# Two slots of a decoder's attention planner issued as one round, with the part-array products together

## The chip, the cores and the metric

One core of one Trainium2 chip runs the whole kernel. The metric is the device time of that core in microseconds; 632.32 us is the median of three runs of the kernel before (630.81 to 632.76).

## The reference, cut to what matters

Two decoder layers over x of shape (8 batches, 128 tokens, 128 channels) and a context of 77 tokens per batch, all float32. Each layer is self-attention, cross-attention and a feed-forward part, each followed by a residual sum and a layer norm.

```python
# layer 0, self-attention: 16 heads of 8 + 32 columns (the 32 are shared by q and k)
attn = softmax(einsum('bqhd,bkhd->bhqk', q * scale, k))
out = einsum('bhqk,bkhd->bqhd', attn, v) @ Wo + bo
# layer 0 and 1, cross-attention: 16 heads of 64, keys and values from the context
out = softmax(q k^T * 64**-0.5) @ v @ Wo
# layer 1, self-attention: 16 heads of 8; the probabilities only weigh the token's own value
att = softmax(einsum('blhd,bmhd->blmh', q, k) * scale, axis=2)
opt = einsum('blmh,blhd->blhd', att, v)
```

Layer 0's feed-forward part is a mixture of 8 experts with capacity, layer 1's a mixture of 16 small experts with two picked. Both are untouched by the change.

## The kernel before, in words

**Units.** The attention of a layer is cut into 64 units of four heads of one batch: 32 of self-attention ("a", `a3.1` is batch 3, group 1) and 32 of cross-attention ("x"). `unit_slots` (L116) puts them in order: `LEAD` (L113) units a first (12 in layer 0, 10 in layer 1), then x and a in turn, then the x units that are left. Unit n is scored in slot n.

**The life of a unit.** TensorE scores it into one of two PSUM banks (`pe_unit_scores`, L459). VectorE takes the negated maximum (L917). ScalarE takes the exponentials into a ring of four buffers (L782). For x, VectorE sums and inverts (L930, L933; in slot n+1, behind that slot's maximum) and GpSimd (POOL) scales the probabilities (L1318; in slot n+2). TensorE flips the four heads (transposes against the identity, `pe_unit_flip`, L485, matmuls of L496; in slot n+3, `FLIP_LAG`). The flipped heads are copied out of PSUM to probs_t: by ScalarE (L789) for a of layer 0 and x of layer 1, by VectorE (L924) for x of layer 0. TensorE multiplies with the values (`pe_unit_values`, L503; in slot n+4, `VALUE_LAG`) and ScalarE copies the result (L797, or L805 for a whole batch of a). In layer 1 the units a have no flip and no values; VectorE only sums them (L938).

**Shapes on TensorE.** All products go through one helper, so their line is L430; they are told apart by their tiles. Scores x (g_x, xt_x), flips, and all jobs but a few use the whole array. Scores a of layer 0 (k_a, q_a) contract over 40 rows that begin at row 0 or 64, those of layer 1 over 8 rows at 0, 32, 64 or 96. Values x (probs_t, v_x) write 64 output partitions at 0 or 64, values a (probs_t, v_a) 32 at 0, 32, 64 or 96. A float32 product shows as two passes (x8 for four heads).

**Jobs.** The rest of the attention is jobs, given to slots by `plan` (L162): xa and xx (transpose of the input, one pass), qa, ka (four blocks of queries or keys each; two each per batch in layer 0, one in layer 1), va (values), ba and ta (turning the result back, four and one transposes), ya and yx (output products, two and sixteen passes). Context jobs (m, g, v) fill slots at the beginning and end of layer 0. `pe_job` (L568) runs them through two PSUM banks. From these, DVE makes y and its statistics, and POOL norms: `gp_after_a`, `gp_norm_a`, `gp_after_x`, `gp_norm_x`, `gp_take` (L1296 to L1364). In layer 1 `gp_after_x` is seven POOL instructions (L1291 to L1354).

**Order.** Every engine walks the slots in the same order, each with its own part, and each engine's queue is in program order. TensorE does in each slot (L628 to L636): scores, flip, values, jobs. VectorE: maximum, copy of a flip if it is its own, sum of the unit of the slot before, jobs, statistics. ScalarE: copy of a flip, exponentials, jobs, copy of values. POOL: scaling, then norms and takes.

Of the kernel before, what the change touches and what calls it, by code (L numbers as in the profile page):

```python
# [1 line left out]

# [13 lines left out]
BATCHES = 8  # L16
# [4 lines left out]
GROUPS = HEADS // GROUP  # L21
# [25 lines left out]
FLIP_LAG = 3  # L47
VALUE_LAG = 4
# [64 lines left out]
LEAD = (12, 10)  # L113


def unit_slots(layer):  # L116
# [8 lines left out]
    slots = [Slot() for _ in range(len(units) + VALUE_LAG + 6)]  # L125
    turn, sides = 0, {"s": 0, "v": 0}
    for u in units:
        slots[u.nth].scored = u
        slots[u.nth + 1].summed = u
        if u.kind == "x":  # L130
            slots[u.nth + 2].scaled.append(u)
        if u.kind == "x" or not LAYERS[layer]["own_values"]:
# [4 lines left out]
            slots[u.nth + FLIP_LAG].flipped = u  # L137
            slots[u.nth + VALUE_LAG].valued = u
# [23 lines left out]
def plan(layer):  # L162
# [7 lines left out]
    for k in range(BATCHES):  # L170
# [6 lines left out]
        if not layer:  # L177
# [6 lines left out]
            put(jobs, last + VALUE_LAG + 1, "ba", k)  # L184
            out = last + (VALUE_LAG + 2 if k in (0, BATCHES - 1) else VALUE_LAG + 3)
# [15 lines left out]
        end = slot_of(layer, "x", k, 3) + VALUE_LAG + 1  # L201
# [71 lines left out]
ALL_SLOTS = [lay_slots(0)]  # L273
NORM_JOBS = [new_job(name, 1, 1, "s") for name in WHILE_NORM]
SENT_JOBS = [new_job(name, 1, 1, "s") for name in WHILE_SENT]
ALL_SLOTS.append(lay_slots(1))
# [4 lines left out]
def decoder(nc, x, ctx_t, consts, attn, cross, null_v, w1, w2, ffn, out):  # L281
    stack = ExitStack()
    with stack:
# [123 lines left out]
        def signals(prefix, names):  # L407
# [3 lines left out]
        PER_LAYER = """scores maxed probs summed summed_a inverted scaled flipped flip_out_v flip_out_s values rsum gathered_a mixed cur_a cur_x  # L411
            biased based st_a st_x mv_a mv_x normed_x gp_a gp_x weigh st_s mv_s st_z mv_z ya2 gp_z gp_s gp_n y_sum weighed"""
        sig = [signals(f"layer{n}", PER_LAYER) for n in range(2)]
# [89 lines left out]
        def pe_unit_values(pe, layer, s, u):  # L503
# [19 lines left out]
            last.then_inc(s["values"], 1)  # L523
# [97 lines left out]
        def pe_layer(pe, layer):  # L621
# [170 lines left out]
        def act_unit_mixed(act, layer, s, u):  # L792

            act.wait_ge(s["values"], u.turn + 1)
# [5 lines left out]
        def act_gather_a(act, layer, s, u):  # L800

            act.wait_ge(s["values"], u.turn + 1)
# [29 lines left out]
        def act_layer(act, layer):  # L832
            s = sig[layer]
            for slot in ALL_SLOTS[layer]:
                if slot.flipped and slot.flipped.side == "s":
                    act_unit_flip_out(act, layer, s, slot.flipped)
                if slot.scored:
                    act_unit_exp(act, layer, s, slot.scored)
                for j in slot.jobs:
                    act_job(act, layer, s, j)  # L840
# [787 lines left out]
```

## Time and profile before

| | before |
|---|---|
| median of three runs | 632.32 us (630.81 to 632.76) |
| profiled execution, its own time | 629.73 us |
| its span | 627.9 us |
| mean granted TensorE clock | 0.881 |
| TensorE busy | 537.3 us, 86% |
| VectorE, ScalarE, GpSimd busy | 308.4, 287.5, 206.6 us |

Durations are read from one profiled execution, whose own time is 629.73 us. A granted clock of 1.00 stands for 2.4 GHz and 0.50 for 1.2 GHz. A row of a timeline gives start, duration, engine and line, tiles written and read, how many instructions are merged, and, in brackets, idle time ahead of them with what ended it ("issue": nothing that the profile shows). PE is TensorE's matmul side, PEld its weight loads, DVE VectorE, ACT ScalarE. A matmul's duration contains its way through the array, so starts, not durations, tell the pace.

### The profile page before, as it was taken

To read this page: it belongs to the slowest core of one execution; us is meant where nothing else is said; L and a number is where in the kernel's file an instruction comes from. 1 tells how busy PE (TensorE), PEld (TensorE's weight loads), DVE (VectorE), ACT (ScalarE), POOL (GpSimd) and SP (SyncE) were. 2 spreads that over 40 slices of the span, in tenths; PEclk is the share of its full clock that TensorE was granted. 3 is DMA by queue.
4 is the path that set the end of the run, shared out by engine and by line. 5 is a ranking of instruction groups with operands and counts; after the bars stand their busy time and mean duration, and the time that the engine had idled before them with its cause. 6 is when DMAs were issued, how large, how long until landed. Compare 5 with 4: busy or idle time off the path is not lost. (4 is left out here: it accounts for less than half of the span.)

```text
span 627.9 us, 10338 instructions
## 1 busy us (share of the span) xinstructions
PE 537.3 (86%) x3348; PEld 386.9 (62%) x3348; DVE 308.4 (49%) x881; ACT 287.5 (46%) x939; POOL 206.6 (33%) x384
## 2 busy tenths in 40 slices
PE   4999889999999999889832877989889868789994
PEld 4866555777778776454832766668667636547663
DVE  1333334645645666230215463665555743168882
ACT  2545445666666643236200453665565754223330
POOL 2000011323313443032016013463563674434443
PEclk9699999999999999979985665797697987889997
DMA  8900000000000000002541000000000000000000
GB/s 317 336 2 0 1 2 0 3 1 1 1 2 1 1 2 2 1 9 68 154 139 25 0 2 0 2 1 2 1 2 1 2 1 1 0 1 9 7 5 13
DMA packets 12208, 17.53 MB, mean 28 GB/s; under 512 B 897, under 2 KB 9729, under 8 KB 11777
## 3 DMA queue, kind: packets, MB, share of 16 engines
q1 hardware_dynamic: 11650, 15.89, 7.5%
q0 software_dynamic: 512, 1.05, 0.6%
q8 instruction: 26, 0.43, 0.3%
q14 instruction: 20, 0.16, 0.1%
HBM read 14.58 MB, written 2.36 MB: 27 GB/s over the span
## 5 line engine op out<-in xcount | busy, mean ns | idle before, releaser
L782 ACT ACTIVATE probs<-bank,negmax 128x128 f32<-128x128 f32 (+2 forms) x512 | 135.4, 351 | 69.9 <-DVE negmax L917 69.1
L917 DVE TENSOR_REDUCE negmax<-bank 128x4 f32<-128x512 f32 (+2 forms) x128 | 73.8, 577 | 93.6 <-PE bank L430 93.2
L1318 POOL TENSOR_TENSOR probs<-probs,xinv 128x308 f32<-128x308 f32 (+1 forms) x64 | 44.9, 704 | 126.2 <-DVE xinv L933 125.8
L430 PE MATMUL bank<-k_a,q_a 40*128 40x128 f32 (+1 forms) x512 | 82.9, 313 | 3.3 <-ACT probs L782 2.3
L430 PEld LDWEIGHTS bank<-k_a,q_a 40*128 40x128 f32 (+1 forms) x512 | 70.2, 213 | 17.6 <-issue 9.9
L430 PE MATMUL bank<-xt_a,attn_sb 128*128 128x128 f32 x384 | 65.0, 329 | 6.0 <-DMA attn_sb<-attn 3.7
L496 PE MATMUL bank<-const_sb,probs 128*128 128x128 f32 (+2 forms) x384 | 64.2, 293 | 4.1 <-POOL probs L1318 4.0
L430 PEld LDWEIGHTS bank<-xt_a,attn_sb 128*128 128x128 f32 x384 | 59.1, 237 | 11.7 <-issue 5.7
L789 ACT COPY probs_t<-bank 128x512 f32<-128x512 f32 (+1 forms) x64 | 37.6, 587 | 53.4 <-PE bank L496 53.4
L496 PEld LDWEIGHTS bank<-const_sb,probs 128*128 128x128 f32 (+2 forms) x384 | 44.7, 141 | 21.3 <-POOL probs L1318 6.1
L430 PE MATMUL bank<-g_x,xt_x 128*128 128x308 f32 (+1 forms) x128 | 52.6, 497 | 3.2 <-ACT xt_x L819 1.7
L430 PE MATMUL bank<-probs_t,v_x 77*64 77x128 f32 (+1 forms) x512 | 47.1, 310 | 2.8 <-ACT mixt_x L797 1.9
L430 PE MATMUL bank<-ctx_all,ffn_sb 128*128 128x308 f32 x128 | 44.2, 462 | 4.2 <-ACT k_a L828 1.7
L430 PEld LDWEIGHTS bank<-probs_t,v_x 77*64 77x64 f32 (+1 forms) x512 | 30.1, 150 | 24.5 <-issue 19.5
L828 ACT ACTIVATE k_a<-bank,kb_scaled 128x128 f32<-128x128 f32 x96 | 27.4, 369 | 25.0 <-PE bank L430 24.3
L430 PE MATMUL bank<-cross_sb,mixt_x 128*128 128x128 f32 x256 | 35.3, 295 | 2.1 <-ACT mixt_x L797 2.1
L430 PE MATMUL bank<-ffn_sb,xt_a 128*128 128x512 f32 (+2 forms) x96 | 35.8, 524 | 1.1 <-ACT xt_a L884 1.1
L430 PEld LDWEIGHTS bank<-cross_sb,mixt_x 128*128 128x128 f32 x256 | 32.4, 206 | 6.0 <-issue 5.8
L1281 POOL TENSOR_TENSOR rstd<-ve,minus_half 128x1 f32<-128x1 f32 x56 | 31.8, 568 | 10.3 <-POOL ve L1280 10.3
L430 PEld LDWEIGHTS bank<-ctx_all,ffn_sb 128*128 128x128 f32 x128 | 21.1, 194 | 22.2 <-ACT g_x L560 7.8
L430 PE MATMUL bank<-cross_sb,ctx_all 128*77 128x512 f32 x64 | 32.8, 649 | 1.3 <-ACT k_a L828 1.1
L560 ACT ACTIVATE g_x<-bank 128x308 f32<-128x308 f32 x40 | 17.2, 431 | 30.7 <-PE bank L430 30.0
(184 smaller groups left out, 752.6 us busy)
## 6 DMA issues: line engine op xcount, KB each, us to landing
cross_sb<-cross SPq DMA_DIRECT2D x2, 2113.5 KB, 14.5
w_sb<-w SPq DMA_DIRECT2D x16, 256.0 KB, 4.9
ffn_sb<-ffn SPq DMA_DIRECT2D x1, 1672.0 KB, 8.1
attn_sb<-attn SPq DMA_DIRECT2D x2, 512.0 KB, 6.1
attn_sb<-attn SPq DMA_DIRECT2D x1, 772.0 KB, 19.1
slots_dram<-hidden SPq DMA_DIRECT2D x1, 640.0 KB, 19.3
outs_dram<-slot_out SPq DMA_DIRECT2D x2, 320.0 KB, 4.3
out<-cur_x SPq DMA_DIRECT2D x8, 64.0 KB, 1.5
```

What stands on the lines that cost most here:

```text
L430: return nc.tensor.matmul(out_ap, lhs, rhs, start=first, stop=last)
L496: last = nc.tensor.transpose(flip_ps[u.turn % 2][0:keys, i * P:(i + 1) * P], probs[:, u.ring, i, 0:keys], ident)
L560: return nc.scalar.mul(to, part, X_SCALE)
L782: last = nc.scalar.activation(probs[:, u.ring, i, 0:keys], scores[:, i, :], ACT.Exp, bias=negmax[:, u.par, i:i + 1])
L789: nc.scalar.copy(probs_t[0:keys, turned, :, :], flip_ps[turned][0:keys, :].rearrange("p (h t) -> p h t", h=GROUP))\
L828: last = nc.scalar.activation(k_a[:, first + i, :], ps[:, i * P:(i + 1) * P], ACT.Identity, scale=cfg["scale"], bias=kb_scaled[:, 4 * n + ...
L917: nc.vector.tensor_reduce(negmax[:, u.par, :], scores_of(layer, u), axis=AX_X, op=ALU.max, negate=True)\
L1281: step(gp.tensor_tensor(rstd[:], ve[:], minus_half[:], ALU.pow))
L1318: gp.tensor_tensor(part, part, xinv[:, u.ring, :].unsqueeze(2).to_broadcast([P, GROUP, keys_of(layer, u)]), ALU.mult)\
```

## The change

From slot `LEAD` on, as long as x and a alternate (slots 12 to 51 in both layers), the x slot and the a slot behind it are one round. TensorE's order in a round is: scores x, flip of an x, the x slot's jobs, values x, values a, scores a, flip of an a, the a slot's jobs. Outside of rounds a slot is now scores, flip, jobs, values. The lags change with it: x is scaled in slot n+1 (before n+2), flipped in slot n+2 (before n+3) and multiplied with its values in the same slot as its flip (before one later); a is flipped in n+2 and valued in the middle of the round after that (n+4). `LEAD` of layer 1 goes from 10 to 12. The planner's slots for yx and its norms move a slot earlier with the values (yx from the second a slot of a batch's pattern to the first), and in layer 1 some jobs with the new lead.

```diff
-FLIP_LAG = 3
-VALUE_LAG = 4
...
-LEAD = (12, 10)
+LEAD = (12, 12)
+def paired(layer, at):
+    return LEAD[layer] <= at < LEAD[layer] + 2 * (BATCHES * GROUPS - LEAD[layer])
+def flip_slot(layer, u):
+    late = not paired(layer, u.nth + 1) and u.nth >= LEAD[layer]
+    return u.nth + (3 if late and (u.kind == "a" or not paired(layer, u.nth)) else 2)
+def value_slot(layer, u):
+    if u.kind == "x":
+        return flip_slot(layer, u)
+    ends = LEAD[layer] - 1 <= u.nth and paired(layer, u.nth + 1)
+    return u.nth + (4 if ends else 3)
...
-            slots[u.nth + 2].scaled.append(u)
+            slots[u.nth + 1].scaled.append(u)
...
-            slots[u.nth + FLIP_LAG].flipped = u
-            slots[u.nth + VALUE_LAG].valued = u
+            slots[flip_slot(layer, u)].flipped = u
+            slots[value_slot(layer, u)].valued = u
...
-        end = slot_of(layer, "x", k, 3) + VALUE_LAG + 1
+        end = value_slot(layer, next(u for u in UNITS[layer] if (u.kind, u.batch, u.group) == ("x", k, 3))) + 1
...
-            for slot in ALL_SLOTS[layer]:
-                if slot.scored:
-                    pe_unit_scores(pe, layer, s, slot.scored)
-                if slot.flipped:
-                    pe_unit_flip(pe, layer, s, slot.flipped)
-                if slot.valued:
-                    pe_unit_values(pe, layer, s, slot.valued)
-                for j in slot.jobs:
+            for slots in ALL_ROUNDS[layer]:
+                x, a = slots[0], slots[-1]
+                if x is a:
+                    if x.scored:
+                        pe_unit_scores(pe, layer, s, x.scored)
+                    if x.flipped:
+                        pe_unit_flip(pe, layer, s, x.flipped)
+                    for j in x.jobs:
+                        pe_job(pe, layer, s, j)
+                    if x.valued:
+                        pe_unit_values(pe, layer, s, x.valued)
+                    continue
+
+                pe_unit_scores(pe, layer, s, x.scored)
+                if x.flipped:
+                    pe_unit_flip(pe, layer, s, x.flipped)
+                for j in x.jobs:
+                    pe_job(pe, layer, s, j)
+                for slot in slots:
+                    if slot.valued:
+                        pe_unit_values(pe, layer, s, slot.valued)
+                pe_unit_scores(pe, layer, s, a.scored)
+                if a.flipped:
+                    pe_unit_flip(pe, layer, s, a.flipped)
+                for j in a.jobs:
                     pe_job(pe, layer, s, j)
```

ScalarE does in a round: flip copy of the x slot, exponentials x, the x slot's jobs, copies of values, exponentials a, flip copy of the a slot, its jobs. VectorE keeps its order but does the sum of slot a (which is that of x) ahead of the a slot's jobs, and the jobs of slot x ahead of its sum:

```diff
+            for slots in ALL_ROUNDS[layer]:
+                for slot in slots:
+                    if slot.scored:
+                        dve_unit_max(dve, layer, s, slot.scored)
+                    if slot.flipped and slot.flipped.side == "v":
+                        dve_unit_flip_out(dve, layer, s, slot.flipped)
+                    if slot is slots[0]:
+                        for j in slot.jobs:
+                            dve_job(dve, layer, s, j)
+                        sums(slot)
+                    else:
+                        sums(slot)
+                        for j in slot.jobs:
+                            dve_job(dve, layer, s, j)
```

POOL walks the slots one by one as before. The semaphore `values` is split into one for x and one for a.

## Rows read from the trace of the kernel before

**Rows 1.** The page, busy time, share of the span and instructions of each engine.

```profile
PE 537.3 (86%) x3348; PEld 386.9 (62%) x3348; DVE 308.4 (49%) x881; ACT 287.5 (46%) x939; POOL 206.6 (33%) x384
```

**Rows 2.** Totals by stretch: length, busy PE, PEld, DVE, ACT, POOL, clock, DMA share, GB/s.

```profile
105.73:206.54 100.81, 99.01 (x857) 77.60 (x856) 57.07 (x140) 65.16 (x227) 31.41 (x56) 1.00 0.01 1
380.85:496.27 115.42, 105.30 (x634) 78.92 (x634) 69.12 (x201) 67.80 (x243) 57.96 (x118) 0.80 0.00 1
433.93:457.35 23.42, 21.36 (x128) 15.97 (x128) 13.39 (x40) 13.20 (x47) 12.25 (x26) 0.78 0.00 1
430.90:444.60 13.70, 11.96 (x92) 9.14 (x88) 8.93 (x26) 9.17 (x33) 8.23 (x18) 1.00 0.01 2
444.60:454.80 10.20, 9.88 (x43) 7.13 (x44) 5.31 (x15) 4.51 (x19) 4.25 (x10) 0.50 0.00 0
```

**Rows 3.** TensorE's waits, the longest of 100 to 210 us, then of 380 to 500.

```profile
PE bank L582 <- DVE y_x L1021: 1.1, 3, 0.4
...
PE bank L585 <- POOL cur_x L1294: 8.0, 2, 6.6
```

**Rows 4.** Timeline of TensorE, one steady round of layer 0.

```profile
157.31 1.16 PE L430 MATMUL bank<-k_a,q_a 40*128 40x128 f32 x8
158.40 0.66 PE L496 MATMUL bank<-const_sb,probs 128*77 128x128 f32 x4
158.99 0.43 PE L430 MATMUL bank<-probs_t,v_a 128*32 128x128 f32 x8
159.35 1.16 PE L430 MATMUL bank<-xt_a,attn_sb 128*128 128x128 f32 x8
160.34 0.69 PE L430 MATMUL bank<-g_x,xt_x 128*128 128x308 f32 x2
160.86 0.60 PE L496 MATMUL bank<-const_sb,probs 128*128 128x128 f32 x4
161.39 0.66 PE L430 MATMUL bank<-probs_t,v_x 77*64 77x128 f32 x8
161.98 0.33 PE L606 MATMUL bank<-const_sb,mix_a 128*128 128x128 f32 x1
```

**Rows 5.** Timeline of weight loads, into and out of values a.

```profile
164.81 0.16 PEld L430 LDWEIGHTS bank<-probs_t,v_a 128*32 128x32 f32 x8 [0.16 <-issue]
165.17 0.30 PEld L430 LDWEIGHTS bank<-attn_sb,mixt_a 128*128 128x128 f32 x2 [0.20 <-issue]
```

**Rows 6.** Timeline of layer 1 at clock 0.50.

```profile
446.56 1.12 PE L430 MATMUL bank<-probs_t,v_x 78*64 78x128 f32 x8
447.61 1.78 PEld L430 LDWEIGHTS bank<-k_a,q_a 8*128 8x128 f32 x8 [0.33 <-issue]
447.61 2.07 PE L430 MATMUL bank<-k_a,q_a 8*128 8x128 f32 x8
449.72 0.69 DVE L917 TENSOR_REDUCE negmax<-bank 128x4 f32<-128x512 f32 x1 [1.98 <-PE bank L430]
```

**Rows 7.** Timeline of layer 0, VectorE and POOL behind the scores of 157.31.

```profile
158.51 0.69 DVE L917 TENSOR_REDUCE negmax<-bank 128x4 f32<-128x512 f32 x1 [0.50 <-PE bank L430]
159.11 0.68 DVE L924 COPY probs_t<-bank 77x512 f32<-77x512 f32 x1
159.71 0.46 DVE L930 TENSOR_REDUCE xsum<-probs 128x4 f32<-128x308 f32 x1
160.57 0.70 POOL L1318 TENSOR_TENSOR probs<-probs,xinv 128x308 f32<-128x308 f32 x1 [2.84 <-DVE xinv L933]
```

**Rows 8.** Timeline of TensorE, two cross slots without jobs.

```profile
210.54 0.79 PE L430 MATMUL bank<-g_x,xt_x 128*128 128x308 f32 x2
...
212.05 0.79 PE L430 MATMUL bank<-g_x,xt_x 128*128 128x308 f32 x2
```

**Rows 9.** Timeline of POOL, first and last of the seven instructions of a cross norm.

```profile
460.91 0.34 POOL L1291 TENSOR_SCALAR r<-mv_z,rinv_z 128x1 f32<-128x1 f32 x1 [1.84 <-DVE mv_z L966]
...
464.94 0.45 POOL L1354 TENSOR_TENSOR y_x<-z,xres 128x128 f32<-128x128 f32 x1 [0.18 <-POOL z L1353]
```

More of the change, by code:

```diff
@@ L1 @@
 from contextlib import ExitStack
+from itertools import chain
 import numpy as np
@@ L270, in lay_slots, with rounds_of @@
     return [start, *slots]
-ALL_SLOTS = [lay_slots(0)]
+def rounds_of(layer):
+    slots = lay_slots(layer)
+    rounds = [[slots[0]]]
+    for at, slot in enumerate(slots[1:]):
+        if paired(layer, at) and (at - LEAD[layer]) % 2:
+            rounds[-1].append(slot)
+        else:
+            rounds.append([slot])
+    return rounds
+ALL_ROUNDS = [rounds_of(0)]
 NORM_JOBS = [new_job(name, 1, 1, "s") for name in WHILE_NORM]
 SENT_JOBS = [new_job(name, 1, 1, "s") for name in WHILE_SENT]
-ALL_SLOTS.append(lay_slots(1))
+ALL_ROUNDS.append(rounds_of(1))
 OF_NAME = {(j.layer, j.name, j.batch): j for j in JOBS if j.name[0] not in "mg" and (j.name[0] != "v" or j.name == "va")}
@@ L409, in signals @@
             return {name: sem(f"{prefix}_{name}") for name in names.split()}
-        PER_LAYER = """scores maxed probs summed summed_a inverted scaled flipped flip_out_v flip_out_s values rsum gathered_a mixed cur_a cur_x
-            biased based st_a st_x mv_a mv_x normed_x gp_a gp_x weigh st_s mv_s st_z mv_z ya2 gp_z gp_s gp_n y_sum weighed"""
-        sig = [signals(f"layer{n}", PER_LAYER) for n in range(2)]
+        PER_LAYER = """scores maxed probs summed inverted scaled flipped flip_out_v flip_out_s values_x mixed cur_a cur_x
+            biased based st_a st_x mv_a mv_x normed_x gp_a gp_x"""
+        OWN = (" values_a rsum gathered_a", " summed_a weigh weighed st_s mv_s st_z mv_z ya2 gp_z gp_s gp_n y_sum")
+        sig = [signals(f"layer{n}", PER_LAYER + OWN[n]) for n in range(2)]
         job, evicted = sem("job"), {"s": sem("evicted_s"), "v": sem("evicted_v")}
@@ L833, in act_layer @@
             s = sig[layer]
[L834 to L839, printed above, removed]
-                    act_job(act, layer, s, j)
-                if slot.valued and slot.valued.kind == "x":
-                    act_unit_mixed(act, layer, s, slot.valued)
-                elif slot.valued and slot.valued.group == GROUPS - 1:
-                    act_gather_a(act, layer, s, slot.valued)
+            for slots in ALL_ROUNDS[layer]:
+                x, a = slots[0], slots[-1]
+                if x.flipped and x.flipped.side == "s":
+                    act_unit_flip_out(act, layer, s, x.flipped)
+                if x.scored:
+                    act_unit_exp(act, layer, s, x.scored)
+                for j in x.jobs:
+                    act_job(act, layer, s, j)
+                for slot in slots:
+                    if slot.valued and slot.valued.kind == "x":
+                        act_unit_mixed(act, layer, s, slot.valued)
+                    elif slot.valued and slot.valued.group == GROUPS - 1:
+                        act_gather_a(act, layer, s, slot.valued)
+                if x is not a:
+                    act_unit_exp(act, layer, s, a.scored)
+                    if a.flipped and a.flipped.side == "s":
+                        act_unit_flip_out(act, layer, s, a.flipped)
+                    for j in a.jobs:
+                        act_job(act, layer, s, j)
         def act_experts(act):
@@ L1367, in gp_layer @@
             s = sig[layer]
-            for slot in ALL_SLOTS[layer]:
+            for slot in chain.from_iterable(ALL_ROUNDS[layer]):
                 for u in slot.scaled:
```

40 lines of the change are left out of this document (18 added, 22 removed).

## The prediction

> **What bounds the kernel now.** I read the page's first part (shares of busy time) first: TensorE is busy 86% of the span, no other engine over half [rows 1]. The totals by stretch then give each stage [rows 2]. From 105.73 to 206.54 us (layer 0, 18 rounds of one cross and one self-attention slot, 5.60 us each) TensorE is busy 99.01 of 100.81 us at full clock, and the largest of its waits in all that time sums to 1.1 us [rows 3]. So layer 0 is bound by TensorE's own work. Layer 1 is not: from 380.85 to 496.27 us the granted clock averages 0.80, stretches at 2.4 GHz (1.00) alternating with some at 1.2 GHz (0.50). Of one batch (433.93 to 457.35 us, 23.42 us, clock 0.78) 44% is at 1.2 GHz. And TensorE waited 8.0 us for cur_x there, 6.6 in one piece [rows 2, 3].
>
> The steady round of layer 0 [rows 4] shows what each piece costs from start to start of the next: scores of a self-attention unit (call it a) 1.09, flip of a cross unit (x) 0.59, values a 0.36, four blocks of queries 0.99, scores x 0.52, flip a 0.53, values x 0.59.
>
> **What the change saves.** In [rows 5] the weight loads of values a begin after 0.16 us of idle, those after them after 0.20, though nothing is waited for. The idle is there where full-array products meet ones on a part. The queries job, eight passes with a switch ahead of it, takes 0.99; scores a, eight passes with a switch on both sides, takes 1.09. So a pass is 0.11, the wait at a switch 0.1, and the first weight load after it, which nothing covers, another 0.1 (less for 32 columns). I price a switch at 0.15 to 0.2. A layer-0 round has six: into and out of values x, scores a, values a. Afterwards: into values x, to values a, to scores a, out, which is four if each boundary costs. Is the boundary of two partial shapes free? At half clock layer 1 goes from values x (64 columns) straight to scores a (8 rows), and the idle is 0.33 us [rows 6]: not free. The pair values x, values a does not stand in this trace, bounds 0 and 0.14. I take 0.12, as it is like the others. So two switches go: 0.36 us a round, 7.2 us in 20 rounds, if TensorE stays the bound. The Trainium skill ("TensorEngine Tiling (Array Packing)", Key Properties) says that changing the tiling mode, not just the tile, drains the engine; by that rule all three inner boundaries cost, and were they free the saving on paper would be 0.7 a round. The trace agrees with the rule in [rows 6]. In the lead-in of layer 0 values a now touch the next scores a, one switch less in some ten slots: -1.5 us. In layer 1, where a has no flip or values, a round goes from four switches to three.
>
> **What it adds: two waits on a short lead.** (1) Unit x scored in round r is now flipped at the head of round r+1, not after its scores a. But VectorE sums x only after the maximum of a, so the path runs: scores a start at S, end S+1.16; maximum from S+1.20, and the next VectorE instruction can start 0.60 later, as the copy does after the maximum in [rows 7]; then sums to the end of the scaling, 159.71 to 161.27, 1.56; so the flip starts at S+3.41 at best (0.05 for the signal). TensorE reaches it after scores a 1.09, flip a 0.50, jobs, scores x 0.52: S+2.11+Ja, Ja being the jobs of the a slot. Now the lead is a whole round longer and [rows 3] show no such wait. (2) Values x stand in the same round as the flip. From flip start F: flip ends F+0.60, VectorE's copy 0.68, so values at F+1.38; TensorE has 0.44 of flips and the x slot's jobs Jx to fill this. Behind that wait in TensorE's queue stand values a, scores a, flip a and all jobs of the a slot, and behind these ScalarE's exponentials of a.
> Together they close a ring: 3.41 + 1.38 + values x 0.59 + values a 0.36 = 5.74 us a round, however little work there is. Work decides only if it is longer. A batch's jobs (0.11 us a pass or transpose, two passes to a product of 128 columns) lie in its four pairs of slots, x slot / a slot, as: va 0.22 / yx+qa 2.64; ka 0.88 / xx+xa 0.22; ba 0.44 / qa 0.88; ta+ka 0.99 / ya 0.22. The round with yx: 2.11+2.64+1.41+0.95 = 7.11. The one into Jx 0.99: 5.88. The others 5.74. Batch 24.47. From 105.73 to 206.54 us, 18 rounds: 4x7.11 + 4x5.88 + 10x5.74 = 109.4 against 100.81: **+8.6 us**, and the heavy first round -0.4. Work that could have averaged out (5.25 a round now without the two switches) does not, because the long round cannot lend to the short ones.
>
> **Layer 0's tail** (x alone, slots 52 on): flip and values in one slot, with max of the new x ahead of the copy. A slot without jobs now takes 1.51 [rows 8]; it becomes 0.52 + 1.38 + 0.59 = 2.5. Slots with about 0.9 of jobs or more hide it (the g products do). Four to five slots are bare, three half covered: +4 us. Layer 0 in all: 8.6 - 0.4 + 4 - 1.5 = **+10.7 us**.
>
> **Layer 1.** LEAD 12 places scores of a2.2 and a2.3, qa and ka ahead of the wait for cur_x: at 1.2 GHz 2.07 us for each scores [rows 6] and as much for each job, 7.6 in all, into the 6.6 us of waiting [rows 3]. Two rounds fewer then remain between x0.0 and a7.3, so they need not start earlier: about 383 us for the first. The ring has no values a: 3.41 + 1.38 + 0.59 = 5.4. POOL adds to it: after_x (460.91 to 465.39 us, 4.5 us [rows 9]) and a take (two more instructions, some 0.9) stand in the x slot ahead of the scaling. They begin about 1.5 after yx, so the scaled unit is there 7.6 after the round's first product, where the ring wants it at 0.52 + 1.38 + 0.59 + 3.41 = 5.9: +2 us a batch, 23.6 at full clock. At 1.2 GHz [rows 6]: max starts S+2.11, the scaling ends 0.60 + 1.56 later, F = S+4.3; flips at half pace and the copy make about 1.8, values 1.05 (446.56 to 447.61): 7.15; with yx 9.5, with queries 8, and 33 a batch with POOL's part. Which clock? Now 44% of a batch is at 1.2 GHz; it fell at 444.60 after a stretch in which TensorE was busy 11.96 of 13.70 us [rows 2]. The new rounds have gaps of 1.7 and 0.7 us in every 5.3. Bounds: none at 1.2 GHz, or all. I take one half, near the present row: 28.3 a batch, 7.1 a round; twelve rounds so, seven lighter at 6.3: 129 us, a7.3 at 512 instead of 496.27: **+16**. Bounds -3 and +39. In the tail behind it the bare slots grow by the same 1 us, but partly inside POOL's chains, which stay: **+4** (0 to +10).
>
> **Costs nothing:** the split of the semaphore values, fewer signals, the rounds' order on POOL (each queue's own order, apart from the places named), ScalarE's a-flip after its exponentials (0.58 us, not wanted before the next middle). SP and its DMAs are not moved. Later parts (experts, last layer) start later by the sum and are otherwise the same.
>
> **Sum.** 10.7 + 16 + 4 = 30.7 us on the profiled execution's 629.73, 660; the median of the runs shown is 632.32, 2.6 above it, so 663.
>
> **Rivals.** *Layer 0 loses its clock too* (B): its rounds get gaps of 1.08 and up to 0.94 us where they had none; a stretch at 1.2 GHz lasted 10.20 us in [rows 2]; it does 5.1 us of full-clock work where the ring would have done 8.8, so costs about 4. Once a batch, five times: +20, 683. For: layer 1's clock falls where TensorE has gaps. Against: layer 0's round still works over 85% of the time. *Layer 1 keeps the clock* (C): its rounds take 23.6 a batch, the term is -3, and only layer 0 and the tails pay: 644. For: rounds have an even beat; against: more idle than now. *The other side, faster* (D): TensorE stays the bound in layer 0 because the scaling is ready when the engine comes to it. It decides in the round with ya alone: S+2.33 against S+3.41. If the path from scores a to scaled probabilities took 2.3 rather than 3.4, all 0.36 x 20 and 1.5 and layer 1's 0.15 x 20 and 6.6 came in: -18, 614. Against: every part of the path has its row. *The switches are not saved at all* because the inner ones all drain is part of the forecast; should values x to values a be free, only the long rounds gain, under 1 us.
>
> **Numbers.** Chances: forecast 0.42, B 0.22, C 0.24, D 0.08, balance within 0.3% 0.04 (0.3%, 1.9 us, is about what this kernel's measurement can tell from no change). Faster 0.08, same 0.04, slower 0.88. Range 638 to 695: below C by its unknown tail, above B by half of layer 1's upper bound; it leaves out D and the ends, 2 in 10.
>
> **What would show it.** Right: in layer 0, TensorE's waits list POOL probs before flips and VectorE's (or ScalarE's) probs_t before values, each near 1 us a round; rounds of 5.74 us and one of 7.1 a batch; four idles by switches instead of six, one between values x and values a; layer 1's 6.6 us wait for cur_x gone; more 1.2 GHz in layer 1. Wrong: layer-0 rounds under 5.4 us, flips that wait for nothing, or a clock in layer 1 above 0.85.

## The result, and the profile after

The changed kernel takes 690.30 us (median of 4 runs, 684.67 to 693.46); the kernel before, run beside it, 632.54 us (4 runs, 630.81 to 633.30). The ratio is 1.0955, 95% interval 1.0897 to 1.1013: slower by 57.8 us between the medians. (A ratio, here and below, can differ by some thousandths from the quotient of the two medians.) The forecast was slower by 30.7 us, to 663 us, in a range that ends at 695 us. The profiled execution of the changed kernel took 693.46 us (span 691.6, mean granted clock 0.82); that of before 629.73 us (span 627.9, clock 0.88).

The page of the changed kernel, busy time by engine, beside [rows 1]:

```profile
PE 568.8 (82%) x3348; PEld 419.2 (61%) x3348; DVE 307.1 (44%) x880; ACT 289.8 (42%) x940; POOL 206.8 (30%) x384
```

The same 3348 recorded passes take 31.5 us more of TensorE's busy time, and the share still falls from 86% to 82%. So there are two losses: the products are slower (the clock), and TensorE is idle for longer. Totals by stretch, of the changed kernel (columns as in [rows 2]); the lines are layer 0's 18 rounds, one dip and the steady stretch in them, layer 1's rounds, one of its batches, and its tail:

```profile
108.44:227.05 118.61, 102.92 (x860) 82.54 (x856) 56.57 (x139) 65.37 (x232) 31.41 (x56) 0.93 0.01 1
123.40:133.60 10.20, 9.30 (x46) 7.64 (x47) 2.77 (x7) 3.45 (x12) 2.90 (x6) 0.50 0.01 2
133.60:205.30 71.70, 62.66 (x566) 49.90 (x565) 36.73 (x90) 42.37 (x151) 20.48 (x38) 1.00 0.00 1
411.55:551.66 140.11, 115.67 (x583) 88.70 (x583) 64.66 (x189) 63.45 (x223) 58.28 (x121) 0.63 0.00 1
500.83:531.51 30.68, 25.71 (x129) 20.30 (x128) 13.39 (x39) 13.43 (x47) 12.10 (x25) 0.61 0.00 0
551.66:607.48 55.82, 40.79 (x244) 28.87 (x242) 19.59 (x70) 24.50 (x82) 25.51 (x50) 0.74 0.00 1
```

Layer 0's rounds: 118.61 us against 100.81, with TensorE busy 3.9 us longer and idle 13.9 us longer. Layer 1's rounds: 140.11 against 115.42, with 51 recorded passes fewer (the longer lead leaves 20 of the 22 rounds; ahead of the rounds there are 35 passes more, in the tail 19), and still 10.4 us more of busy time and 14.3 us more of idle. Laid out by milestones, after minus before:

| stretch | before | after | difference | forecast |
|---|---|---|---|---|
| start to the first full round of layer 0 | 105.7 | 108.4 | +2.7 | -1.9 |
| layer 0, 18 rounds | 100.8 | 118.6 | +17.8 | +8.6 |
| layer 0, tail | 57.8 | 61.7 | +4.0 | +4 |
| to layer 1's first scores | 82.4 | 85.2 | +2.8 | 0 |
| to the wait for cur_x in layer 1 and past it | 34.2 | 37.6 | +3.4 | +2 |
| layer 1, rounds | 115.4 | 140.1 | +24.7 | +14 |
| layer 1, tail | 44.6 | 55.8 | +11.2 | +4 |
| last norms, experts, output | 87.0 | 84.1 | -2.9 | 0 |

The first line can't be told from no effect: up to that point the profiled executions of the changed kernel and of experiment 7, whose order is the same so far, take 108.4 and 102.7 us, with the loads. For the same reason the 1.9 us that the forecast expected there is neither shown nor refuted.

TensorE's waits in layer 0's rounds, where [rows 3] had nothing above 1.1 us (total, times, longest):

```profile
PE bank L525 <- POOL probs L1380: 9.6, 13, 1.1
PE bank L459 <- DVE probs_t L978: 4.4, 10, 0.7
PE bank L459 <- ACT xt_x L865: 1.7, 1, 1.7
```

The first two are the waits of the forecast, ahead of the flip and ahead of the values. The third, which the forecast did not have, is a single wait for ScalarE's copy of xt_x. It ends at 123.94 us, where the first stretch at 1.2 GHz has just begun. TensorE's timeline over one steady round, the one to lay beside [rows 4]:

```profile
162.82 1.16 PE L459 MATMUL bank<-k_a,q_a 40*128 40x128 f32 x8
163.91 0.66 PE L525 MATMUL bank<-const_sb,probs 128*128 128x128 f32 x4
...
164.62 0.68 PE L459 MATMUL bank<-g_x,xt_x 128*128 128x308 f32 x2
166.23 0.66 PE L525 MATMUL bank<-const_sb,probs 128*77 128x128 f32 x4 [0.93 <-POOL probs L1380]
166.73 0.60 PE L639 MATMUL bank<-const_sb,slot_out 128*128 128x128 f32 x4
167.68 0.66 PE L459 MATMUL bank<-probs_t,v_x 77*64 77x128 f32 x8 [0.34 <-DVE probs_t L978]
168.26 0.42 PE L459 MATMUL bank<-probs_t,v_a 128*32 128x128 f32 x8
168.62 0.60 PE L459 MATMUL bank<-k_a,q_a 40*128 40x128 f32 x3
```

Scores a start at 162.82, the flip of x at 166.23, 3.41 us later, as the path was worked out. From flip to values x it is 1.45 (forecast 1.38), and to the next scores a another 0.94 (0.95). A round is 5.80 us (forecast 5.74). And the path itself, VectorE and POOL in the same round:

```profile
164.01 0.69 DVE L971 TENSOR_REDUCE negmax<-bank 128x4 f32<-128x512 f32 x1 [2.19 <-PE bank L459]
164.62 0.46 DVE L984 TENSOR_REDUCE xsum<-probs 128x4 f32<-128x308 f32 x1
165.48 0.70 POOL L1380 TENSOR_TENSOR probs<-probs,xinv 128x308 f32<-128x308 f32 x1 [2.13 <-DVE xinv L987]
```

VectorE had stood idle for 2.19 us ahead of the maximum of a, and began the sum of x only behind it, at 164.62. ScalarE had finished the probabilities of x well before, at 162.2. The weight loads in the middle of this round show the boundaries:

```profile
168.26 0.16 PEld L459 LDWEIGHTS bank<-probs_t,v_a 128*32 128x32 f32 x8 [0.17 <-issue]
168.62 0.52 PEld L459 LDWEIGHTS bank<-k_a,q_a 40*128 40x128 f32 x4 [0.20 <-issue]
```

Values x to values a costs 0.17 us of idle in the load queue, values a to scores a 0.20, as much as the boundaries with full-array products in [rows 5]. The Trainium skill ("TensorEngine Tiling (Array Packing)", Key Properties) says that a change of tiling mode drains TensorE; by that rule grouping three partial shapes saves two boundaries of six, not four, and these two lines agree.

Layer 1's waits of TensorE from 411.6 to 551.7 us, then in its tail from 551.7 to 607.5 us:

```profile
PE bank L525 <- POOL probs L1380: 8.3, 8, 1.5
PE bank L459 <- ACT probs_t L835: 7.9, 15, 0.7
PE bank L611 <- POOL cur_a L1366: 6.1, 3, 2.2
...
PE bank L459 <- ACT probs_t L835: 10.2, 10, 3.4
PE bank L525 <- POOL probs L1380: 2.5, 3, 0.8
```

The third line is POOL's own work, the place where the forecast had put 2 us a batch; but it does not show as a late flip. POOL works through the cross norm of the batch first, writes cur_a behind it, and TensorE's job xa waits for cur_a, 2.2 us at the longest.

### The profile page after: what moved, and what is told of

It reads as the page before. It is cut to its first block and busy times, and to the rows that moved or that the text cites. A ratio compares the mean times of both kernels' runs of the same rounds, so it can differ in the third digit from the quotient of the medians.

```text
span 691.6 us, 10338 instructions
## 1 busy us (share of the span) xinstructions
PE 568.8 (82%) x3348; PEld 419.2 (61%) x3348; DVE 307.1 (44%) x880; ACT 289.8 (42%) x940; POOL 206.8 (30%) x384
## 5 line engine op out<-in xcount | busy, mean ns | idle before, releaser
L459 PE MATMUL bank<-k_a,q_a 40*128 40x128 f32 (+1 forms) x512 | 92.3, 338 | 1.4 <-ACT k_a L874 1.1
L525 PE MATMUL bank<-const_sb,probs 128*128 128x128 f32 (+2 forms) x384 | 70.9, 315 | 21.3 <-POOL probs L1380 21.3
L459 PEld LDWEIGHTS bank<-k_a,q_a 40*128 40x128 f32 (+1 forms) x512 | 78.5, 235 | 14.5 <-issue 10.3
L525 PEld LDWEIGHTS bank<-const_sb,probs 128*128 128x128 f32 (+2 forms) x384 | 48.2, 152 | 52.2 <-POOL probs L1380 37.5
L459 PE MATMUL bank<-xt_a,attn_sb 128*128 128x128 f32 x384 | 68.7, 344 | 5.6 <-DMA attn_sb<-attn 3.8
L459 PEld LDWEIGHTS bank<-xt_a,attn_sb 128*128 128x128 f32 x384 | 63.7, 254 | 8.1 <-DMA attn_sb<-attn 4.1
L459 PE MATMUL bank<-g_x,xt_x 128*128 128x308 f32 (+1 forms) x128 | 58.5, 546 | 3.1 <-ACT xt_x L865 1.7
L459 PE MATMUL bank<-cross_sb,mixt_x 128*128 128x128 f32 x256 | 45.9, 354 | 2.0 <-ACT mixt_x L843 2.0
L459 PEld LDWEIGHTS bank<-cross_sb,mixt_x 128*128 128x128 f32 x256 | 43.9, 265 | 4.4 <-issue 4.3
L874 ACT ACTIVATE k_a<-bank,kb_scaled 128x128 f32<-128x128 f32 x96 | 27.5, 377 | 23.6 <-PE bank L459 23.5
L1343 POOL TENSOR_TENSOR rstd<-ve,minus_half 128x1 f32<-128x1 f32 x56 | 31.8, 568 | 10.9 <-POOL ve L1342 10.9
L843 ACT COPY mixt_x<-bank 128x256 f32<-128x256 f32 x64 | 24.3, 380 | 22.3 <-PE bank L459 22.2
```

Of the source, the lines that this page charges most:

```text
L459: return nc.tensor.matmul(out_ap, lhs, rhs, start=first, stop=last)
L525: last = nc.tensor.transpose(flip_ps[u.turn % 2][0:keys, i * P:(i + 1) * P], probs[:, u.ring, i, 0:keys], ident)
L843: nc.scalar.copy(mixt_x[:, 2 * u.group:2 * u.group + 2, :], value_bank(layer, u)[:, 0:2 * P].rearrange("p (b t) -> p b t", b=2)).then_inc( ...
L874: last = nc.scalar.activation(k_a[:, first + i, :], ps[:, i * P:(i + 1) * P], ACT.Identity, scale=cfg["scale"], bias=kb_scaled[:, 4 * n + ...
L1343: step(gp.tensor_tensor(rstd[:], ve[:], minus_half[:], ALU.pow))
```

## The experiments

Every kernel was timed in rounds with the kernel before on the same chip; ratios are against it, with 95% intervals, and times are medians. Four questions stand in front: are the two short leads the cause in layer 0; is anything gained by grouping the products alone; what is the clock's part; and what do the longer lead and POOL do in layer 1.

**1. The sum of x ahead of the maximum of a** (changed kernel, one place in VectorE's order)

```
         for slot in slots:
+            if slot is not slots[0]:
+                sums(slot)
             if slot.scored:
                 dve_unit_max(dve, layer, s, slot.scored)
...
-                sums(slot)
```

> The changed kernel with one edit: in a round VectorE sums and inverts the cross unit before it takes the maximum of the self-attention unit, not after. Ring theory (two waits on a short lead): the first link, scores a -> maximum -> sum -> scaling -> flip of x (3.41 us), is cut, so a round of layer 0 is 2.11 + jobs of the a slot + 1.38 + 0.95, a batch of four 21.9 us where the changed kernel takes 24.7 and the kernel before 22.95; the clock dips of layer 0 go (8 us), layer 1's rounds shrink too: total 640 to 655, waits of flips on POOL probs nearly gone, waits of values x on probs_t stay. Rival (the time is lost to the short lead of values x alone, or to the clock by itself): under 5 us of gain, 685 to 690.

Measured: 664.85 us, ratio 1.0556 (1.0477 to 1.0635); the loss is 36.1 us instead of 57.8 by this one move. The time is 10 us above the upper end of what was expected. TensorE's waits in layer 0's rounds:

```profile
PE bank L459 <- DVE probs_t L978: 4.7, 7, 0.9
PE bank L639 <- ACT xt_x L865: 2.5, 3, 0.8
```

The wait for POOL probs, 9.6 us, has left the list. The rounds are 5.28, 5.47, 5.01 and 7.18 us in a steady batch, 22.94, where the changed kernel has 24.73 and the kernel before 22.95. The two that were expected at 4.66 have their place in the trace. In the one of 5.28, the job behind the flip waits 0.8 us for ScalarE's copy of xt_x (the second line above). In the one of 5.01, the flip comes sooner, VectorE is still in the statistics of y_a and the maximum of the new x when the copy of the flip is due, and values x wait for that copy:

```profile
172.93 0.60 PE L525 MATMUL bank<-const_sb,probs 128*77 128x128 f32 x4
173.58 0.45 DVE L971 TENSOR_REDUCE negmax<-bank 128x4 f32<-128x308 f32 x1
173.95 0.68 DVE L978 COPY probs_t<-bank 77x512 f32<-77x512 f32 x1
174.68 0.66 PE L459 MATMUL bank<-probs_t,v_x 77*64 77x128 f32 x8 [0.93 <-DVE probs_t L978]
```

The expected end of the dips did not come. Layer 0's 18 rounds, in totals by stretch:

```profile
108.46:217.93 109.47, 100.54 (x860) 83.66 (x857) 57.41 (x139) 64.18 (x232) 31.12 (x56) 0.92 0.01 1
```

Four steady batches and the last two rounds (4.54 and 4.42) would make 100.7 us, as in the kernel before (100.81). The other 8.8 us are three stretches at 1.2 GHz, and within them the single wait for xt_x, which by experiment 2 is worth 0.9. So in layer 0 this one move takes the ring's whole loss away, and what is left there is nearly all the clock.

Layer 1's rounds fell from 140.1 to 125.8 us by the same move. So the first wait is a cause in both layers. Its removal leaves over half of the loss.

**2. Values a issued ahead of values x** (changed kernel)

```
-                for slot in slots:
+                for slot in slots[::-1]:
                     if slot.valued:
                         pe_unit_values(pe, layer, s, slot.valued)
```

> The changed kernel with values a issued ahead of values x in the middle. Ring theory: values a need nothing of this round, so they leave the ring and fill the wait for the flip's copy: every ring-bound round of layer 0 is shorter by just values a, 0.36 us (5.80 to 5.44), some 6.5 us in 18 rounds, layer 1 untouched; total about 683, less if a dip of the clock goes with it. Rival (layer 0 is bound by TensorE's work or by the switches): the order of the two is indifferent, 690. The number of switches stays four.

Measured: 680.65 us, 1.0808 (1.0742 to 1.0875). The rounds without long jobs are 5.44 us where they were 5.80; TensorE's timeline of one:

```profile
157.61 1.15 PE L459 MATMUL bank<-k_a,q_a 40*128 40x128 f32 x8
...
161.02 0.66 PE L525 MATMUL bank<-const_sb,probs 128*77 128x128 f32 x4 [0.93 <-POOL probs L1380]
...
162.04 0.43 PE L459 MATMUL bank<-probs_t,v_a 128*32 128x128 f32 x8
162.46 0.66 PE L459 MATMUL bank<-probs_t,v_x 77*64 77x128 f32 x8
```

From scores a to the flip there are 3.41 us, the same path as before; the 0.36 us of values a has gone into the wait for the copy. That is the ring: what is queued behind the wait lengthens the round, what is put ahead of it does not. In layer 1, where a has no values product, the rounds stay (140.6 against 140.1). A steady batch of layer 0 is 23.98 us, 0.75 less than in the changed kernel; yet its 18 rounds fell by 10.9 us, from 118.61:

```profile
108.75:216.44 107.69, 95.31 (x858) 75.98 (x856) 56.40 (x139) 65.27 (x231) 31.41 (x56) 1.00 0.01 2
```

The larger part of that is the clock: both dips are gone (the round with the single wait for xt_x takes 6.34 us at 2.4 GHz, 0.9 more than its like), although the waits for POOL probs (9.6 us in all) stand as they were. Experiment 1 took those waits away and kept dips. So neither of the two says which idle time starts a dip.

**3. Only the order of TensorE's products** (kernel before, its lags and its lead; each round issued as scores x, flip a, jobs x, values x, values a, scores a, flip x, jobs a)

```
-            for slot in ALL_SLOTS[layer]:
...
+                for j in x.jobs:
+                    pe_job(pe, layer, s, j)
+                for slot in both:
+                    if slot.valued:
+                        pe_unit_values(pe, layer, s, slot.valued)
+                pe_unit_scores(pe, layer, s, a.scored)
+                if a.flipped:
+                    pe_unit_flip(pe, layer, s, a.flipped)
+                for j in a.jobs:
+                    pe_job(pe, layer, s, j)
```

> The kernel before, its lags, slots and lead (12, 10), and only TensorE's issue order changed inside a round: scores x, flip a, jobs x, values x, values a, scores a, flip x, jobs a. Four switches a round instead of six in layer 0, three instead of four in layer 1, and the leads stay long. If the switches are worth 0.36 us a round: layer 0's 18 rounds 100.8 -> 94.3 us, a batch 22.95 -> 21.5, layer 1 a few us, total 620 to 628. Rival (the grouping itself costs, by the later flip of x or values a waiting for ScalarE's copy): 632 or more, with waits on probs_t or POOL probs in the list.

Measured: 627.05 us against 628.74, 0.9976 (0.9939 to 1.0013): no difference that this can tell. A steady batch of layer 0 fell from 22.95 to 21.90 us, so the saving is there, 1.04 us a batch where the forecast had 1.44. Its totals by stretch (layer 0's rounds, layer 1's rounds):

```profile
101.53:200.63 99.10, 95.80 (x860) 78.33 (x857) 55.70 (x140) 64.34 (x228) 31.42 (x56) 0.98 0.01 1
374.46:490.47 116.01, 105.20 (x633) 82.17 (x633) 69.10 (x201) 67.57 (x243) 58.04 (x118) 0.77 0.00 1
```

TensorE is busy 3.2 us less in layer 0, and the stretch is 1.7 us shorter. Layer 1 gains nothing: 116.0 against 115.4 us, at a clock of 0.77 against 0.80. Grouping the part-array products is worth about 1 us a batch where TensorE is the bound, and nothing where it isn't. It needed neither the short lags nor the longer lead.

**4. Useless products in the gaps** (changed kernel; ahead of the wait for the scaled unit, four products of the identity with itself, written to the bank that the flip then overwrites, so that the wait for the free bank now comes first; work added, none left out)

```
+            if u.kind == "x" and paired(layer, u.nth):
+                for i in range(4):
+                    mm(flip_ps[u.turn % 2][:, i * P:(i + 1) * P], ident, ident)
             if u.kind == "x":
                 pe.wait_ge(s["scaled"], u.own + 1)
```

> The changed kernel with four more products (identity by identity, eight passes, 0.9 us at full clock) ahead of each flip of a cross unit of the rounds, before the wait for its scaling, into the bank that the flip then overwrites; the output is unaffected. If the low clock is a result of the gaps and carries a good part of layer 1's loss: the granted clock in layer 1 rises from about 0.63 to over 0.8 and the dips of layer 0 go: 660 to 675 although TensorE does 36 us more work. If the ring alone carries the loss: the clock rises or not, and the total stays within 686 to 700, as the added work lies in waits in most rounds and costs up to 0.9 us in the round of yx.

Measured: 668.69 us, 1.0614 (1.0552 to 1.0676). The loss is 40 us instead of 57.8, with more work done. Totals by stretch, layer 0's rounds and layer 1's:

```profile
106.70:224.10 117.40, 110.47 (x1005) 94.16 (x1001) 56.82 (x139) 66.04 (x232) 31.45 (x56) 1.00 0.01 2
404.78:535.47 130.69, 112.96 (x734) 94.52 (x734) 64.38 (x189) 62.16 (x223) 57.99 (x121) 0.82 0.00 1
```

The granted clock rose from 0.93 to 1.00 in layer 0 and from 0.63 to 0.82 in layer 1. In layer 0 the two dips (worth some 7 us) are gone, but the long rounds pay for the fill (6.36 and 8.04 instead of 5.95 and 7.18), and it comes out at 117.4 against 118.6. In layer 1 it is 9.4 us net. This gives the clock's part in layer 1 as at least 9.4 us of the 24.7.

**5. The lead of layer 1 back to 10** (changed kernel), and **6. the lead of 12 in the kernel of experiment 3**

```
-LEAD = (12, 12)
+LEAD = (12, 10)
```

> The changed kernel with the lead of layer 1 back at 10 (22 rounds and ten lone cross units instead of 20 and twelve). My forecast counted the two units more ahead of the first cross unit as filling a 6.6 us wait for cur_x, two rounds fewer behind it. If that holds, the lead back at 10 costs 5 to 12 us (two rounds of 7 us against two lone slots of about 4, and the wait returns): 695 to 702, the stretch from the first scores of layer 1 to its first cross unit 34 us as in the kernel before instead of 37.6. Rival (the wait was not filled, since with the lead of 12 that stretch measured 3 us longer, not shorter in work per wait): no change or a gain, 684 to 691.

> The regrouped order with the old leads (measured 0.998 of the kernel before) and the lead of layer 1 at 12. If filling the cur_x wait is worth what the forecast said, 5 us less: 620 to 624 against 627. Rival (layer 1's tail takes back what its head gives, as the tail is bound by POOL's norms of the last batches): 627 within 2.

Measured: with lead 10 the changed kernel takes 719.69 us, 1.1467 (1.1406 to 1.1528), a loss of 91.6 us against 57.8 with 12. With lead 12 the kernel of experiment 3 takes 653.74 us, 1.0419 (1.0359 to 1.0478), a loss of 25.7 us where there was none with 10. Neither was expected: the first had been put at 695 to 702 us, the second at 620 to 629. TensorE's waits in layer 1, of the first (from 400 to 600 us) and then of the second (all of its attention):

```profile
PE bank L614 <- POOL cur_x L1356: 33.4, 6, 6.6
```

```profile
PE bank L496 <- POOL probs L1336: 21.1, 6, 9.3
PE bank L585 <- POOL cur_x L1312: 17.0, 6, 4.3
```

So the lead and the order belong together. With lead 10, the new rounds wait for POOL's norms, up to 6.6 us at once. With lead 12, the old lags lose in another place: against experiment 3, the profiled execution takes 8.7 us more in layer 1's rounds, though they are two fewer, and 18.3 more in its tail (62.9 against 44.7), and the wait of 9.3 us for a unit that POOL has not scaled is one of the tail. Why POOL comes so late there was not followed.

**7. The lone cross units with their values a slot later** (changed kernel)

```
     if u.kind == "x":
-        return flip_slot(layer, u)
+        return flip_slot(layer, u) + (not paired(layer, u.nth))
```

> The changed kernel with the values of lone cross units one slot after their flip, as before. Lead theory: the bare slots of both tails lose the wait for the flip's copy, 1 us each: layer 0 from a7.3 to yx.7 61.7 -> 57 to 58 us (58 before), layer 1 55.8 -> 45 to 49 us (44.6 before), total 675 to 681. Rival (layer 1's tail is longer through its low clock or POOL's norms): layer 0 gains its 4, layer 1 under 3, 683 to 687.

Measured: 694.12 us, 1.1057 (1.0982 to 1.1131): nothing gained, where 675 to 681 us had been expected, and 683 to 687 by the rival. TensorE's waits in layer 1's tail, beside the last two lines of the changed kernel's waits above:

```profile
PE bank L525 <- POOL probs L1380: 8.1, 6, 2.7
PE bank L459 <- ACT probs L828: 3.5, 1, 3.5
```

The bare slots did become shorter (layer 0: 2.2 us from 2.59; layer 1: 1.75 from 2.49), but the tails did not (64.6 against 61.7 us, 57.9 against 55.8): in place of the wait for the copied flip stands one for POOL's scaled unit. The edit does a second thing: the planner sets yx and its norms by the slot of the last values, so for the last batches they move a slot later too. How much of the missing gain that eats is not shown; in layer 1 the waits for POOL probs, 8.1 us where they were 2.5, show that the copy is not what alone sets the tail.

**8. POOL's take (the next batch into cur_a) ahead of its norms** (changed kernel)

```
-        slot.pool += pool.get(at, ())
+        slot.pool += sorted(pool.get(at, ()), key=lambda what: what[0] != "take")
```

> The changed kernel with POOL's take (copy of the next batch into cur_a, which the transpose xa of the same round waits for) ahead of the cross norm that fell into the same slot, not behind it. The trace of the changed kernel has TensorE waiting about 2 us for cur_a once a batch in layer 1. If that wait is what POOL adds to the ring: three or four times 2 us, more with the clock: layer 1's rounds 140 -> 128 to 134, total 678 to 685. Rival (the scaling that comes behind norm and take binds next, as the forecast had it): the wait moves to POOL probs and under 2 us are won, 688 to 690.

Measured: 684.32 us, 1.0888 (1.0813 to 1.0962), a loss of 56.2 us against 57.8, with overlapping intervals. In the profiled executions layer 1's rounds are 133.1 us against 140.1, as expected (128 to 134). The wait for cur_a (6.1 us) is gone from the list of waits, that for POOL probs is larger by 3.3:

```profile
PE bank L525 <- POOL probs L1380: 11.6, 10, 1.9
```

So POOL's order within its slot is a smaller cause: by the profile 7 of the 24.7 us of layer 1's rounds, with part of the wait moved to another place, and on the whole kernel no gain that the intervals can tell.

**9. Edits 1, 2 and 8 together**

> The changed kernel with three of the edits together: the sum before the maximum, values a ahead of values x, take ahead of the cross norm. If the links add up (the first alone measured 5.01 us for a short round of layer 0 instead of 5.80, the second takes 0.36 off): short rounds 4.65, a batch of layer 0 21.3, below the 22.95 of the kernel before; layer 1's rounds 126 minus 7 = 118; total 640 to 650, still over the kernel before, as the tails and the lead-in of layer 1 are untouched. Rival (one of the links hides behind another, so that the gains don't add): over 655.

Measured: 654.88 us against 630.68, 1.0346 (1.0293 to 1.0399), between what was expected (640 to 650) and the rival (over 655). A layer-0 batch is 22.6 us (5.29, 5.47, 4.66, 7.15), its rounds 103.3 us; layer 1's rounds 122.5 us at a clock of 0.70, with ACT probs_t (10.0 us) and POOL probs (5.1) still ahead of TensorE. Of 58 us, 34 are undone by order alone. By the profile, what is left stands mostly in layer 1: 7.0 us in its rounds, 9.9 in its tail, 8.5 from the end of layer 0's tail to the first of the rounds; layer 0 and its start have 5.4, and the end gives back 4.3.

**10. Useless products in the kernel of experiment 3**, and **11. more of them**

```
+            if layer and name in ("xa", "ya") and k >= 3:
+                for i in range(4):
+                    mm(ps[:, i * P:(i + 1) * P], ident, ident)
```

`k` is the batch, so the jobs of batches 3 to 7 have four products each ahead of them: 40 products, or 80 passes. Experiment 11 adds two more products ahead of each flip of layer 1.

> The regrouped order with the old leads, and in layer 1 four products of the identity by itself (eight passes, 0.9 us at full clock) ahead of what the jobs xa and ya of batches 3 to 7 wait for, into the job's own bank; the output is unaffected. The trace of the regrouped kernel has TensorE waiting 0.5 to 1.0 us at each of them and the clock falling right after. If those gaps bring the clock down: layer 1's rounds at a clock over 0.9 instead of 0.77, a batch 23.3 -> 19 to 21, total 612 to 620. Rival (the clock falls by the other gaps or by the small products themselves): the clock stays under 0.85, 626 to 632.

> The same with two more products (0.44 us at full clock) ahead of each flip of a cross unit in layer 1. If the low clock needs more filling than at xa and ya: clock 0.95 and over, the added 14 us of work paid in part: 610 to 620. If the work added is simply paid: 632 to 640.

Measured: 617.08 us against 630.68, 0.9784 (0.9726 to 0.9841); with more, 619.25, 0.9814 (0.9780 to 0.9848). Both beat both kernels. Totals by stretch, layer 1's rounds, of the first and of the second:

```profile
377.64:485.14 107.50, 99.61 (x699) 80.70 (x698) 69.24 (x201) 66.93 (x243) 57.82 (x118) 0.88 0.01 1
```

```profile
377.06:485.53 108.47, 103.22 (x771) 85.66 (x770) 69.12 (x202) 67.89 (x244) 58.16 (x119) 0.93 0.01 1
```

66 recorded passes more take 5.6 us less of busy time than in experiment 3 (99.61 against 105.20), since the clock went from 0.77 to 0.88. With more of them it reached 0.93, and the stretch got no shorter: what the clock gave, the added products took.

**12. The same useless products in the kernel before, its order untouched**

> The kernel before, TensorE's order untouched, with the four surplus products (product of the identity with itself, into the job's own bank, overwritten by it) ahead of the waits of layer 1's jobs xa and ya from the third batch on. The experiment with the regrouped order and these products gained 2.2 per cent. Theory 'the clock': the gain came from layer 1 alone (115.4 to 107.5 us for its rounds, granted clock 0.80 to 0.88), the order itself was worth nothing; then this kernel gains the same there, 7 to 8 us in the rounds of layer 1, and at most loses the 1.4 us that the order gave layer 0: about 620, ratio 0.98 to 0.985. Rival 'the order helps the clock': the regrouped order, with fewer boundaries, is what lets the filled rounds keep the clock; then this one stays at 628 to 632, clock in layer 1's rounds at or below 0.82.

Measured: 617.72 us against 628.31, 0.9861 (0.9813 to 0.9909). Layer 0's rounds, then layer 1's:

```profile
106.30:207.12 100.82, 99.02 (x858) 77.61 (x857) 57.05 (x140) 65.36 (x227) 31.41 (x56) 1.00 0.01 1
380.06:484.41 104.35, 97.05 (x699) 75.79 (x698) 68.94 (x201) 67.46 (x243) 57.98 (x118) 0.93 0.01 1
```

Layer 0 is as before (100.82 against 100.81 us). Layer 1's rounds are 11.1 us shorter, at 0.93 instead of 0.80. So the gain of experiment 10 needs nothing of the new order; the rival, that the order helps the clock, falls. The intervals of experiments 10 and 12 overlap, and which of the two is the faster stays open.

## Why the prediction was right, and which of its steps and sizes were off

**The sign and the ring** held. In layer 0 the ring of two waits was forecast at 5.74 us a round and measured at 5.80; the round into the queries at 5.88 and 5.95; the one with yx at 7.11 and 7.18; a batch at 24.47 and 24.73. Experiments 1 and 2 each take out one piece of that ring, and the round shortens by it where nothing else is in the way. The total lay inside the range, but 27 us above the forecast and nearer to rival B's 683, and the steps below say where those 27 us are. POOL probs and probs_t stand in the waits as announced, the inner boundaries each cost their 0.17 to 0.20 us, and the long wait for cur_x at layer 1's start is gone.

**The saving of switches** was priced at 0.36 us a round, 1.44 a batch. Experiment 3 has it alone, at 1.04 a batch. In the changed kernel it is inside the ring and worth nothing. (A round has two inner boundaries, not three as one sentence of the prediction has it; its count of four and the price don't hang on that.)

**Layer 0's rounds** were +8.6 by forecast and are +17.8. The ring itself accounts for +9.7 (four batches of 24.73 and two rounds of 5.80 make 110.5). The other 8.1 us are rounds of 8.41, 9.49 and 10.36 us where 5.80, 7.18 and 7.18 would stand, all in two stretches at 1.2 GHz (one of them the 10.20 us from 123.40 in the table by stretch). They hold 4.9 and 3.2 us (in the first, 0.9 for the wait for xt_x), near the 4 that rival B had for one, but there are two of them and not one a batch: from 133.60 to 205.30 us the clock stayed at 1.00 with waits in three rounds of four. The forecast had taken layer 0's clock as safe, and in that step it was wrong. That the dips follow from the two waits, as rival B has it, is not shown: experiment 1 without the first wait has three, experiment 2 with it none.

**Layer 0's tail**: +4 forecast, +4.0 measured, but not for the reason given alone. Bare slots take 2.59 us (forecast 2.5), yet TensorE also waits 4.4 us once for cur_x there, and the granted clock is 0.92 where it was 1.00, both of which the forecast did not have; and experiment 7, which shortens the slots, does not shorten the tail. The size was right partly by luck.

**Ahead of layer 1's rounds** the forecast let 7.6 us of work fill a wait of 6.6 (which ends where the rounds begin, at 380.85), and put the first cross unit 2 us later. It came 3.4 later: TensorE's busy time there grew by 9.1 us (34.47 from 25.36), and only 5.7 of them went into former idle time.

**Layer 1's rounds** were the mis-sized term: 28.3 us for each of three full batches by forecast, 28.2, 30.3 and 30.7 measured, 4.3 more in all; and 6.3 us for each of seven lighter rounds by forecast, 50.9 for them measured (7.3 each), 6.8 more. The forecast took half the time at 1.2 GHz. A clock of 0.61 over the batch from 500.83 us means 78%, and with the forecast's own two values (23.6 and 33) 78% gives 30.9, where 30.7 was measured. For the two batches ahead of it (clock 0.72 and 0.61) the same working gives 28.9 and 30.9, measured 28.2 and 30.3. So the prices fit, and the share between them was what was off. The share had been chosen near the old one, though the new rounds had more gaps, and the prediction had said so against rival C. Behind the last full batch it shows most: the kernel before ran that part (481.10 to 496.27 us) at a clock of 1.00, the changed kernel (531.51 to 551.66) at 0.58. That the gaps lower the clock is what experiment 4 shows: with them filled it is 0.82. POOL's part, 2 us a batch by forecast, is there as a wait for cur_a, 6.1 us in three batches, and in another place: it holds up xa, not the flip.

**Layer 1's tail** is +11.2 where +4 stood with an upper bound of 10. The forecast counted 1 us for each bare slot. It left out that the clock falls here too, 0.74 after 0.81, and TensorE waits for ScalarE's copy up to 3.4 us in one piece. What makes the long piece was not tried by itself.

**Not forecast and not explained**: +2.8 us from layer 0's tail to layer 1's first scores, where the runs with the new order take 79.4 to 86.4 us and those with the old 79.8 to 82.4; and -2.9 at the end. The latter shows up in experiments 1, 2, 4, 8 and 9 as well (82.4 to 82.7 us), and not in 5 and 7 (86.5 and 86.3), both with the new order. Its cause is open.

The sum by stretches is 63.7 us for the profiled pair; the medians differ by 57.8, since the profiled execution of the changed kernel was the slowest of its four, and that of the kernel before, with 629.73 us, quicker than its median.

## What to carry to other kernels

When an order is changed to save a fixed cost on the bound engine, work out the longest path through the other engines between two uses of one buffer: a round cannot be shorter than that ring, and whatever is queued behind the wait is part of it. The cheapest cure may be on another engine: here one move in VectorE's order won 21.7 of the 57.8 us. Try the order without the shorter lags first; here it kept its 1 us a batch and cost nothing. Where a stretch alternates between 2.4 and 1.2 GHz, price each microsecond of new idle with the clock in mind, and not at the share of slow time that the old kernel had.

## What the runs showed of the hardware

Products that compute nothing made the kernel faster. In the kernel before, 65 more passes of them in layer 1's rounds (699 against 634 recorded), each set ahead of a job that waits, raised the granted clock from 0.80 to 0.93, cut TensorE's busy time from 105.30 to 97.05 us and the stretch from 115.42 to 104.35. The gaps in the kernel before were small. Of TensorE's waits in layer 1's rounds (380.85 to 496.27 us; total, times, longest) these are the one that sums to most and the one that is longest:

```profile
PE bank L430 <- ACT mixt_a L821: 3.8, 4, 1.0
...
PE bank L585 <- POOL cur_x L1294: 1.4, 1, 1.4
```

The Trainium skill ("TensorE: Matmul & The Clock Gate", the section "A second HAM failure mode: psum-queue depth-cycling") says of one kernel that its TensorE, idle for short moments between groups of products, swung between the two clock levels. Layer 1 here agrees: in the kernel before the clock swings with no wait over 1.4 us, and filling the waits raised its mean from 0.63 to 0.82 (experiment 4), 0.77 to 0.88 (10), 0.77 to 0.93 (11) and 0.80 to 0.93 (12). Layer 0 shows that short waits alone do not decide it: from 133.60 to 205.30 us of the changed kernel the clock stayed at 1.00 with waits of up to 0.9 us.

The gain has an end. Experiment 11 added 72 recorded passes to experiment 10, won 0.05 of clock, and took 108.47 us where 107.50 had stood.
